# A graph attention block with experts: two stages put in another order

### What does this kernel compute?

```python
def reference(x, src, dst, edge_attr, ...):
    xn = layernorm(x)
    q, k, v = xn @ Wq.T + bq, xn @ Wk.T + bk, xn @ Wv.T + bv    # heads of 32
    e = edge_attr @ We.T
    alpha = sum(q[dst] * (k[src] + e)) / sqrt(32)
    p = softmax of alpha over the edges of each dst
    out = segment_sum((v[src] + e) * p, dst)
    x_r = xn @ Wskip.T + bskip
    beta = sigmoid(concat(out, x_r, out - x_r) @ Wbeta.T)
    y = layernorm(xn + beta * x_r + (1 - beta) * out) * ln1_g + ln1_b
    x = x + layernorm(y + gelu(y @ W1.T + b1) @ W2.T + b2) * ln2_g + ln2_b
    m = layernorm(x)
    shared = relu(relu(m @ sW1 + sb1) @ sW2 + sb2) @ sW3 + sb3
    expert = relu(relu(m @ eW1 + eb1) @ eW2 + eb2) @ eW3 + eb3  # 4 of them
    w = softmax of the top 2 of softmax(m @ gW + gb)
    return x + shared + sum(expert * w)
```

### Which lines change?

In the stage of gathers: F (the gathered rows) has eight buffers in place of four, gathers are issued six groups ahead in place of two, indices eight ahead in place of six; scores are two groups ahead in place of one, with two buffers for the softmax weights Pw; the turning of keys (ft) is split over the turn of a group, zt of the group before comes between two of its pieces; loads of edges wait for ea_rows in place of the sums. In the last stage: layernorm's reciprocal root is a power on GpSimd in place of Ln and Exp on ScalarE; expert outputs and combine of a part come a round later, directly behind W2; the first two expert layers come behind them; stores are issued by SyncE; gate_sum is split off from after_attention and comes earlier.

```diff
-                F = [sbt(s2, f"F{i}", [P, T, FP]) for i in range(SLOTS)]
+                F = [sbt(s2, f"F{i}", [P, T, FP]) for i in range(GB)]
...
-                IDX, F3N, AHEAD = 32, 64, 6
+                IDX, F3N, AHEAD, GA = 32, 64, 8, 6
...
-                                    sp.wait_ge(slot_free, it * GB + (j + 3))
+                                    sp.wait_ge(ea_filled, it * GB + (j + 1))
                                     sp.sem_inc(load_turns, 1)
-                                    load_edges(at[k], at[k + 1], j + 2)
+                                    load_edges(at[k], at[k + 1], j + SLOTS)
...
+                        for s in range(SLOTS, GB):
+                            pool.memset(F[s][:, :, 0:KV], 0.0).then_inc(blank, 1)
+                        pool.wait_ge(blank, 15)
+                        for j in range(GA):
                             pool.wait_ge(idx_ready, j + 1)
                             gather(j)
...
-                                    pool.wait_ge(slot_free, it * GB + (j + 3))
+                                    pool.wait_ge(slot_free, it * GB + (j + GA + 1))
...
-                                    gather(j + 2)
+                                    gather(j + GA)
+                        it = blocks_done(pool, longest)
+                        for j in range(SLOTS, GA):
+                            pool.wait_ge(gathered[j], it * (16 * T) + 16 * T)
...
-                                    neq((j + 2) % SLOTS, bass.ds(b * GB + (j + 2), 1), ...)
...
-                                    maximum((j + 1) % GB, it * GB + (j + 2))
+                                    maximum((j + 2) % GB, it * GB + (j + 3))
+                                    neq((j + 3) % SLOTS, bass.ds(b * GB + (j + 3), 1), ...)
...
-                                    weights((j + 1) % GB, it * GB + (j + 2))
-                                    act.wait_ge(slot_free, it * GB + (SLOTS + j + 1))
+                                    act.wait_ge(slot_free, it * GB + (GB + j + 1))
                                     act.activation(Zs[:, :], pZ[:, 0:ZW], ACT.Copy).then_inc(z_out, 1)
-                                    for q in range(len(PAIRS)):
-                                        m = j * len(PAIRS) + q
-                                        ft_out(j, q, RING0 + m, rb + (m + 1))
-                                    ea_out((j + 1) % SLOTS, it * GB + (j + 2))
+                                    ea_out((j + 1) % GB, it * GB + (j + 2))
+                                    ft_out(j + 4, 0, RING0 + m + 2, rb + (m + 3))
...
+                                    pe.wait_ge(p_done, it * GB + (j + 2))
+                                    scores((j + 2) % GB, (j + 2) % SLOTS)
+
+                                    pe.wait_ge(ring_emptied, rb + (m - 1))
+                                    ft(s3, 1, RING0 + m)
...
+                                    pe.wait_ge(z_out, it * GB + (j + 1))
+                                    zt((j + GB - 1) % GB)
+
                                     pe.wait_ge(ring_emptied, rb + m)
+                                    ft(s3, 2, RING0 + m + 1)
...
                                     for t in range(KB):
-                                        z = z_part(s, t)
+                                        z = z_part(j, t)
                                     z.then_inc(slot_free, 1)
...
                                     ea_rows((j + 1) % SLOTS)
                                     pe.wait_ge(p_done, it * GB + (j + 2))
-                                    pt()
...
-                                    zt(j)
+                                    pt(j + 1)
+
+                                    pe.wait_ge(gathered[s4], it * (16 * T) + 16 * T * ((j + 4) // GB + 1))
+                                    pe.wait_ge(ring_emptied, rb + (m + 1))
+                                    ft(s4, 0, RING0 + m + 2)
```

The last stage (gpsimd, vector, tensor):

```diff
+                    def rstd(p):
+                        lns[0] += 1
+                        pool.wait_ge(var_ready, lns[0])
+                        pool.tensor_tensor(rs3[:, 0:wd[p]], vr3[:, 0:wd[p]], half[:, 0:wd[p]], ALU.pow).then_inc(rstd_ready, 1)
...
-                    for s in range(NS + 1):
+                        gate_sum(1)
+                    for s in range(NS + 2):
                         if s + 1 < NS:
                             after_attention(s + 1)
-                        if s >= 1:
+                        if 1 <= s <= NS:
                             gates(s - 1)
                         if s + 2 < NS:
                             divide_by_sum(s + 2)
                         if s < NS:
                             add_ffn(s)
-                            after_ffn(s)
-                        if s >= 1:
-                            combine(s - 1)
+                        if s >= 2:
+                            combine(s - 2)
                         if s + 2 < NS:
                             skip_less_out(s + 2)
+                            gate_sum(s + 2)
+                        if s < NS:
+                            after_ffn(s)
...
-                    def rstd(p):
...
-                        act.activation(lv3[:, w], vr3[:, w], ACT.Ln, bias=eps3[:, 0:1]).then_inc(rstd_ready, 1)
-                        act.wait_ge(rstd_ready, 2 * lns[0] - 1)
-                        act.activation(rs3[:, w], lv3[:, w], ACT.Exp, scale=-0.5).then_inc(rstd_ready, 1)
...
                             for j in range(wd[s]):
                                 node_major(nat_at["w2", s] + j, ...)
-                        if c >= 0:
+                        if s + 1 < NS:
+                            rows_of_y(s + 1)
+                        if s + 2 < NS:
+                            rows_of_x(s + 2)
+                        if o >= 0:
+                            pe.wait_ge(hid_emptied, hid_at["e2", o] + NE)
+                            for j in range(wd[o]):
+                                cols, n = slice(j * P, (j + 1) * P), nat_at["out", o] + j * (1 + NE)
+                                node_major(n, [(sh2[:, cols], sW3[:, :])])
+                                for e in range(NE):
+                                    node_major(n + 1 + e, [(e2[:, e, cols], eW3[:, e, :])])
+                        if s + 2 < NS:
+                            skip(s + 2)
+                        if 0 <= c < NS:
                             for e in range(NE):
                                 hidden("e1", c, e, P, ...)
...
                                 hidden("e2", c, e, EH2, [(eW2[:, e, :], e1[:, e, 0:wc])])
-                        if s + 1 < NS:
-                            rows_of_y(s + 1)
...
-                        if c >= 0:
...
-                                node_major(n, [(sh2[:, cols], sW3[:, :])])
```

More of the change, by code:

```diff
@@ L478, in build @@
                 qh = [sbt(s2, f"qh{i}", [P, KD, HP // ON, C]) for i in range(2)]
-                Pw = sbt(s2, "Pw", [P, SW])
+                Pw = [sbt(s2, f"Pw{i}", [P, SW]) for i in range(2)]
                 PT = sbt(s2, "PT", [P, KB, P])
@@ L506, in build @@
                 RB = len(PAIRS) * GB
-                RING0 = 2 * len(PAIRS)
-                assert RB % 2 == 0 and GB == 2 * SLOTS and len(PAIRS) == KB
+                RING0 = 3 * len(PAIRS) + 1
+                assert RB % 2 == 0 and RING0 % 2 == 0 and GB == 2 * SLOTS and len(PAIRS) == KB
                 we_landed = sem("we_landed")
@@ L514, in build @@
                 f3_landed = [sem(f"f3_landed{i}") for i in range(SLOTS)]
-                gathered = [sem(f"gathered{i}") for i in range(SLOTS)]
-                IDX, F3N, AHEAD = 32, 64, 6
+                gathered = [sem(f"gathered{i}") for i in range(GB)]
+                IDX, F3N, AHEAD, GA = 32, 64, 8, 6
                 slot_free, idx_ready = sem("slot_free"), sem("idx_ready")
@@ L575, in _ @@
                         sp.dma_start(We[:, :, :], a["W3"].rearrange("(k p) f -> p k f", p=P)[:, :, 0:DE]).then_inc(we_landed, 16)
-                        for j in range(2):
+                        for j in range(SLOTS):
                             load_edges(at[2 * j], at[2 * j + 1], j)
@@ L726, in _ @@
                         ch.step(dve.tensor_copy(nMo[:, :], nM[:, 0, :]))
-                        for j in range(2):
+                        for j in range(3):
                             neq(j, slice(j, j + 1), F3N)
@@ L793, in weights @@
                             act.wait_ge(max_done, value)
-                            act.activation(Pw[:, :], pS[:, 0:SW], ACT.Exp, bias=nMn[:, j:j + 1],
+                            act.activation(Pw[j % 2][:, :], pS[:, 0:SW], ACT.Exp, bias=nMn[:, j:j + 1],
                                            accum_out=lsum[:, j:j + 1]).then_inc(p_done, 1)
@@ L816, in _ @@
                                 n += 1
-                        weights(0, 1)
-                        ea_out(0, 1)
+                            if j == 1:
+                                weights(0, 1)
+                                ea_out(0, 1)
```

(120 more changed lines are left out.)

114 lines of the change are left out of this document (59 added, 55 removed).

### Where does the old version spend its time?

The page is one execution under the profiler, slowest core; times in us unless marked ns, Lnnn a source line. Parts: engine busy times, 40 slices in busy tenths (PEclk is TensorE's granted clock), DMA queues, the critical chain, the costliest instruction groups (busy, mean ns, idle before and its releaser), DMA issues. The chain is left out here.

```text
span 3914.2 us, 77635 instructions
## 1 busy us (share of the span) xinstructions
PE 3539.5 (90%) x22914; PEld 2185.8 (56%) x22914; DVE 1990.8 (51%) x5550; ACT 1675.7 (43%) x3636; POOL 2048.3 (52%) x2100
## 2 busy tenths in 40 slices
PE   5879999999999999999999999999948898898988
PEld 2445555555555555555555555555535555555645
DVE  6344444544454554454554454454456555555553
ACT  2234444444444444444444444444424434334342
POOL 3067777777777777777777777777700000000000
PEclk9979999999999999999999999999978888888887
DMA  6467777777777777777777777777620000000000
GB/s 206 162 162 197 192 194 196 198 196 195 195 197 195 196 196 198 197 196 197 198 202 194 195 196 194 198 196 198 159 77 21 22 17 22 17 22 20 11 14 14
DMA packets 637776, 572.41 MB, mean 146 GB/s; under 512 B 430486, under 2 KB 523991, under 8 KB 637700
## 3 DMA queue, kind: packets, MB, share of 16 engines
q0 software_dynamic: 159616, 429.57, 37.1%
q1 hardware_dynamic: 478100, 142.10, 17.3%
HBM read 632.99 MB, written 33.05 MB: 170 GB/s over the span
## 5 line engine op out<-in xcount | busy, mean ns | idle before, releaser
L610 POOL DMA_INDIRECT F<-kv_rows,srcg x1970 | 1996.6, 1014 | 689.0 <-issue 595.9
L686 DVE COPY PT<-pPT 128x384 f32<-128x384 f32 x393 | 219.2, 558 | 1139.6 <-PE pPT L876 1137.3
L883 PE MATMUL pZ<-F,PT 128*64 128x320 f32 x4704 | 744.7, 435 | 0.0
L856 PE MATMUL ring<-ident,F 128*128 128x128 f32 x3940 | 605.3, 285 | 130.6 <-ACT FT L788 122.1
L856 PEld LDWEIGHTS ring<-ident,F 128*128 128x128 f32 x3940 | 418.6, 141 | 417.4 <-ACT FT L788 215.1
L788 ACT ACTIVATE FT<-ring 128x512 f32<-128x512 f32 (+1 forms) x1182 | 579.1, 525 | 68.2 <-PE ring L856 10.3
L794 ACT ACTIVATE Pw<-pS,nMn 128x384 f32<-128x384 f32 x393 | 226.8, 577 | 870.8 <-DVE nMn L681 832.9
L1168 POOL DMA_DIRECT2D out_dram<-accb x13 | 9.8, 750 | 1046.5 <-DVEq L1330 1046.5
L883 PEld LDWEIGHTS pZ<-F,PT 128*64 128x64 f32 x4704 | 368.4, 136 | 253.7 <-issue 1.8
L869 PE MATMUL pS<-F,G 80*64 80x320 f32 x1572 | 299.4, 459 | 0.0
L866 PE MATMUL pS<-FT,qh 128*32 128x320 f32 x3144 | 294.1, 446 | 1.2 <-issue 0.7
(11 more groups left out here) (214 smaller groups left out, 4477.8 us busy)
## 6 DMA issues: line engine op xcount, KB each, us to landing
F<-in_edge_attrT SPq DMA_DIRECT2D x788, 80.0 KB
F<-kv_rows,srcg POOLq DMA_INDIRECT x1970
F<-in_dst SPq DMA_DIRECT2D x788, 20.0 KB
srci<-src_front SPq DMA_DIRECT2D x796, 1.5 KB, 3.2
kv_rows<-kvs SPq DMA_DIRECT2D x7, 1792.0 KB, 6.7
qb<-q_cols SPq DMA_DIRECT2D x100, 64.0 KB
U<-in_x SPq DMA_DIRECT2D x7, 896.0 KB, 10.9
xn_rows<-xs SPq DMA_DIRECT2D x7, 896.0 KB, 6.7
```

Source lines behind the costliest of these rows:

```text
L610: pool.indirect_dma_start(out=F[s][:, t, 0:KV], out_offset=None, in_=kv_d, in_offset=bass.IndirectOffsetOnAxis(ap=srcg[j % GB][:, col:col ...
L686: dve.tensor_copy(PT[:, :, :], pPT[:, 0:SW].rearrange("p (t r) -> p t r", r=P)).then_inc(pt_emptied, 1)
L856: m = pe.transpose(ring[n % 2][:, k * w + (t - t0) * P:k * w + (t - t0 + 1) * P], F[j][:, t, k * P:(k + 1) * P], ident[:, :])
L883: m = pe.matmul(pZ[rows, 0:ZW], PT[:, t, rows], F[s][:, o * TO + t, D:FP], start=(t == 0), stop=(t == KB - 1))
```

### What were the times without the change?

| what | value |
|---|---|
| median of three runs | 3915.66 us |
| the profiled execution: its time, its span | 3916.25 us, 3914.2 us |
| busy, share of the span: TensorE, VectorE, ScalarE, GpSimd | 90%, 51%, 43%, 52% |
| 1000 to 2000 us (gathers): TensorE busy, granted clock, GpSimd busy | 953 us, 1.00, 761 us |
| 3300 to 3600 us (last stage): TensorE busy, granted clock, VectorE busy, ScalarE busy | 263 us, 0.85, 173 us, 114 us |

### What was predicted before the run?

GpSimd was taken to set the pace of the gathers, and TensorE's pause and half clock to cost the last stage; 3915.7 - 8 - 147 = 3761 us, predicted as 3760 us, range 3685 to 3850.

### Did it help?

Faster: a run takes 5.8% less time than it did.

The changed kernel takes 3686.92 us (median of three runs, 3686.82 to 3689.32) against 3915.66 us before: 229 us less, a ratio of 0.9416 with a 95% interval of 0.9397 to 0.9434. The profiled execution has a span of 3685.2 us.

The account below looks back on a forecast made before the run.

Parts of the forecast that it names:

- 8 us off for the stage of gathers: Stage of gathers: at best 35.9 us of GpSimd's pauses go, against four more groups of gathers and four memsets; 8 us gained.
- 147 us off for the last stage: Last stage: 12 us expected back in each of 12.25 full-width rounds, 147 us.
- the mechanism of the last stage: Last stage: TensorE stands 5.44 us in the expert outputs because VectorE waits for ScalarE's Ln and Exp with table loads.
- the expert outputs ran at half the clock: Last stage, behind TensorE's pause: 0.45 us a record for 256 columns, about 20 us long, some 10 us lost a round.
- 15 us of pause and slow clock: Last stage, each round: TensorE's 5.44 us pause in the expert outputs and some 10 us lost at half clock behind it.
- 4 us of smaller waits: Last stage, each round: 4 us of smaller waits, counted with the 15 us from which 12 us should come back.
- the deduction of some 7 us a round: Last stage: of 15 and 4 us only 12 come back; VectorE's longer queue between rounds and GpSimd's power eat the rest.
- sets the pace: Stage of gathers: once TensorE's short waits for the ring are removed, GpSimd, as close to its own limit, sets the pace.
- the 35.9 us of waits for TensorE: Stage of gathers: GpSimd's pauses that come from TensorE being late, 35.9 us in all, the most that can go.
- the 20 more gathers: End of the stage of gathers: four more groups, 20 x 1.31 = 26 us of cost, partly behind the last groups.
- The four memsets: Start of the stage of gathers: four added memsets, counted as a cost without a size of their own.
- The way to slower: Last stage: slow power on GpSimd puts VectorE behind TensorE, 3 x 3 us in 13 rounds, about 3950 us; slower 0.06.

### Why was the prediction right?

The prediction was 3760 us with a range of 3685 to 3850, and faster with a chance of 0.91. It took 8 us off for the stage of gathers and 147 us off for the last stage. The time is 3686.92 us. The direction and the mechanism of the last stage were right: TensorE stood because VectorE waited for Ln and Exp on ScalarE, and lost more behind the pause at half the clock. The sizes were not: both terms were too small (21 and 208 us in the traces), so the errors added up, and that the time still lies inside the range, by 2 us, is luck.

**The main cause.** The reciprocal root of the layernorms left ScalarE. With that alone, all other work in its old order, the kernel took 3729.88 us against 3917.39 on the same chip (ratio 0.9523, 0.9507 to 0.9539): 187.5 of the 229 us. In the old kernel Ln and Exp stood in ScalarE's in-order list among the pieces of the feed-forward layers, and each brought a table load of 1.283 us. VectorE waited 4.01 and 5.51 us for them behind W2, reached the expert outputs late, and TensorE stood 5.44 us there. As a power on GpSimd the root takes 1.01 us for a part of four blocks, and VectorE waits 1.18 us. A round of the last stage (one part of four blocks) fell from 82 to 64.6 us: the pause of 5.44 us was gone, so was the low clock (9.6 us, next paragraph), and so were two waits of TensorE for ScalarE of 1.14 and 0.79 us.

**Half of it is the clock.** The prediction said that the expert outputs ran at half the clock for some 20 us behind the pause and that some 10 us a round were lost there. That was right in kind and near in size. With the pause filled by matmuls of no use, all waits kept, the kernel took 3822.03 us (ratio 0.9756, 0.9736 to 0.9775): 95 us come back by holding the clock at 1.00 where it had been 0.50. Most rounds fell to 72.4 us. Of the 9.6 us, 7.9 were lost behind the pause, in 18 us of work at 0.50, and 1.7 in a short second stretch at 0.50, at the first shared layer, which the prediction did not name.

**The term that was mis-sized: the last stage.** The prediction took 12 us back in each of 12.25 rounds, 147 us, out of 15 us of pause and slow clock and 4 us of smaller waits. The stage gave 208 us, which is 17.0 for each of 12.25 rounds; the full rounds in the middle of the stage gave 18.5. The step that failed is the deduction of some 7 us a round, on the ground that VectorE's longer queue and GpSimd's power would eat them. They ate almost nothing: VectorE's waits for the root fell from 150.4 us in all (87.1 and 63.3) to 44.7 (29.8 and 14.9), and TensorE runs at a clock of 1.00 with 294.6 of 300 us busy.

**No shares were given to order and power.** The prediction listed the order (combine directly behind the sums of W2, expert outputs a round later) and the power together, and before the runs I held the order for the main cause. It is not. With the new order, the new stage of gathers and Ln and Exp still on ScalarE, the kernel took 3871.75 us in one listing and 3802.07 us in a better one. With the 19.5 us of the gathers taken off, the order was worth 26 us in the first and 94 us in the second, because pauses came back at other places. Order and power do not add, since both go for the same pause. On top of the power, the order and what comes with it are worth some 16 to 23 us: in the traces the last stage takes 869.0 us with the power alone (3723.7 - 2854.7) and 852.5 us with everything, and the medians, with the 19.5 us of the gathers taken off, differ by 23 us.

**The smaller term: the gathers.** The prediction said that GpSimd is as close to its own limit as TensorE and then sets the pace, so that of GpSimd's pauses only the 35.9 us of waits for TensorE can be won. That GpSimd sets the pace was right: TensorE came to wait 71.3 us for gathers between 300 and 2700 us, where before it waited 112.2 us for ScalarE. The reading of the 35.9 us was not. Of these 100 waits, 98 are the ordinary pause between two gathers with TensorE's name beside it; and 97 pauses that the page calls GpSimd's own are longer than the ordinary 0.30 us, as the first of these two lines of the kernel before:

```profile
2810.06 1.00 POOL L610 DMA_INDIRECT F<-kv_rows,srcg  x1 [0.66 <-issue]
...
2815.40 1.00 POOL L610 DMA_INDIRECT F<-kv_rows,srcg  x1 [0.30 <-PE pZ L883]
```

Together the pauses beyond 0.30 us came to some 31 us (5 with TensorE's name), and with gathers issued further ahead all are gone; what the 97 waited for, the profile does not name. That 31 is close to 35.9 is luck. A gather's own time also fell, from 1014 to 1010 ns, 7 us in all, and the 20 more gathers cost 26 us: from the first gather to the end of the last it went from 2628.4 us for 1970 to 2616.6 us for 1990, 11.8 us less. The sum of 8 us was too small because of the end. The 20 more gathers run while TensorE finishes its last groups, so from the last gather to the next stage it takes 7.2 us where it took 17.7. The four memsets took 8.75 us on GpSimd in time in which it had been idle, and the first gather started only 1.2 us later. In all the stage ends 21.0 us sooner; with the old last stage behind it the new stage of gathers gave 3897.91 us against 3917.39, 19.5 us less (ratio 0.9951, 0.9934 to 0.9967).

**The way to slower** that was named, a slow power on GpSimd, did not come: it had been put at 3 us, for which no row was given, and takes 1.01 us. Its sum does not come out either: 3 x 3 us in 13 rounds are 117 us, which lead from 3761 to 3878 us and not to 3950.

### What carries over to other kernels?

Before an order is rebuilt, look at which engine the late one waits for: here nearly all of a pause of TensorE was three steps away, in two small functions on ScalarE and their table loads, and moving them to an idle engine was worth more than a new order of the whole stage (187.5 us against 26 or 94 us, by how well ScalarE's list was made). Two remedies for one pause do not add. A pause of TensorE is to be costed with the stretch at half clock behind it, which here cost more than the pause itself (9.6 us a round against 5.44); filling the pause with matmuls of no use is a quick way to measure that. When two engines are both near their limit, the gain from helping one is bounded by the idle time of the other, plus what changes at the ends of the stage; that idle time is better counted as the pauses beyond the ordinary one than by the name of the engine that the profile puts beside them.

### What did the runs show of the hardware?

The time that the low clock lasts does not follow the length of the pause. In the kernel before, behind a pause of 5.44 us TensorE was busy for some 18 us at 0.50 before the clock rose; in the kernel with the new order and Ln and Exp on ScalarE, behind a pause of 6.81 us in the sums of W2 it rose after some 4 us of work. The runs don't show why.

Ln directly before Exp cost two table loads. The chain of waits of the kernel before has

```profile
3310.95 1.28 ACT L1374
3312.23 0.01 issue
3312.24 0.30 ACT lv L1374
3312.54 0.02 issue
3312.56 1.28 ACT L1376
```

and the whole kernel 39 loads at each of the two lines. The Trainium skill, "ScalarE: Activation LUTs", section "Table sets: the hidden batching unit", says that Ln and then Exp cost one load, since one set holds both; this trace disagrees, and the measurement decides. The section "What ACT_TABLE_LOAD costs" of the same page of the Trainium skill gives 1283 ns for the load, which agrees with the 1.283 us here, and some 1380 ns of drain besides, of which these rows show nothing: 0.02 us pass between an activation and the load behind it and 0.01 us between the load and the Ln.
